# A message-passing layer on one core: the edge loop re-ordered into waves of two groups, with the dense stage inside it and the residual sum of the output stage on TensorE

### What is the reference?

```python
up0 = h0 @ W_up0
up1 = jnp.einsum('ncx,cd->ndx', h1, W_up1)
r = jax.nn.silu(edge_rbf @ M1)
r = jax.nn.silu(r @ M2)
r = jax.nn.silu(r @ M3)
tpw = (r @ M4).reshape(-1, 4, C)
x0 = up0[snd]
x1 = up1[snd]
m0e = tpw[:, 0] * x0 * sh0[:, None] + tpw[:, 3] * jnp.einsum('ecx,ex->ec', x1, sh1) * inv3
m1e = tpw[:, 1][:, :, None] * x0[:, :, None] * sh1[:, None, :] + tpw[:, 2][:, :, None] * x1 * sh0[:, None, None]
msg0 = jax.ops.segment_sum(m0e, rcv, num_segments=n)
msg1 = jax.ops.segment_sum(m1e, rcv, num_segments=n)
# dense stage: A = msg @ W_lin; B0, B1 = polynomials of A0 and |A1|^2; o = B @ WB + h @ Wsc
# norm: n0, n1 = o normalised over all nodes
# output: layernorm(x + concat(n0, n1)), per node
```

### What was edited?

The loop runs in waves: in wave w TensorE works on four pairs of groups at once. It makes the third layer of pair w+1, the folds of pair w-2, the second layer of pair w+2, the first segment sum of pair w-1, the first layer of pair w+3, the first radial of pair w, then the second segment sum and the second radial. The sums and the folds have a buffer for each group of a pair. Gathers are made by pairs: eight in a row once the pair two before has been multiplied and summed. Edge data (sender indices, harmonics) come by small DMAs for each four groups, where they were loaded whole before, and ScalarE's copies of the indices go.

The dense stage moves into the loop: every fourth wave, three iterations of eight groups behind, one chunk of 128 nodes is taken through it with ten matmuls on TensorE, and the same polynomial on ScalarE and VectorE; only the last chunk comes after the loop. The sums for the norm are taken chunk by chunk as well. In the output stage two of the four components are added on TensorE (o times a diagonal matrix plus x times the identity, into one accumulation), the other two on GpSimd after VectorE scaled o. A second pass over all edges is made if a group reaches back into nodes whose chunk was already taken; before, only if a window overflowed.

```diff
-LAST_I = GROUPS // U - 1
+PAIRS = -(-USED // 2)
+UN = 8
+LAG = 3
+WAVES = UN // 2
+AHEAD = 6
+NC = UN * 8
+ITERATIONS = USED // UN
+HALF_TILES = UN // 2 * G
 TILES = GROUPS * G
+LAST_TILES = TILES - ITERATIONS * UN * G
 HALF = -(-N // (2 * P)) * P
 NODES = 2 * HALF
-CH = 200
-CHUNKS = HALF // CH
+CHUNKS = -(-N // (2 * NC))
...
+def layers_before(w):
+
+    return min(w * 3 + AHEAD, PAIRS * 3 - 1) if isinstance(w, int) else w * 3 + AHEAD
...
+def run(engine, wave):
+
+    for i in range(LAG):
+        for q in range(WAVES):
+            wave(i, q)
+    with engine.Fori(LAG, ITERATIONS - 1) as i:
+        for q in range(WAVES):
+            wave(i, q)
+    for w in range((ITERATIONS - 1) * WAVES, PAIRS + 2):
+        wave(*divmod(w, WAVES))
...
+    node_ps = ctx.enter_context(nc.psum_tensor("node_ps", [P, 512], f32))
+    linear_part = node_ps[:, 0:COMP * NC].rearrange("p (k n) -> p k n", k=COMP)
+    output_part = node_ps[:, COMP * NC:2 * COMP * NC].rearrange("p (k n) -> p k n", k=COMP)
...
+                def copy_sums(j, complete):
+
+                    act.wait_ge(added, complete)
+                    if not first(j):
+                        act.wait_ge(a_ready, j)
+                    nc.scalar.activation(sums[:, :, :].rearrange("p h (s n) -> p h s n", s=2),
+                                         acc[:, :, bass.ds(j * (2 * NC), 2 * NC)].rearrange("p h (n s) -> p h s n", s=2),
+                                         ACT.Identity)\
+                      .then_inc(sums_copied, 1)
...
+                def wave(i, q):
+                    w = i * WAVES + q
+                    n = layers_before(w)
+                    if not first(w, 2):
+                        for r in range(2):
+                            if exists(w - 2, r):
+                                move((w - 2) * 2 + r, r)
+                    if to_come(w, 1):
+                        hidden(n, 2, w + 1, (q + 1) % 2)
+                    if to_come(w, 2):
+                        hidden(n + 1, 1, w + 2, q % 2)
+                    if not first(i, LAG):
+                        if q == 1:
+                            copy_sums(i - LAG, i * UN)
+                        if q == 2:
+                            copy_a(i - LAG)
+                            polynomials(i - LAG)
+                        if q == 3:
+                            copy_o(i - LAG)
+                            measure_o1(i - LAG)
+                    if to_come(w, 3):
+                        hidden(n + 2, 0, w + 3, (q + 1) % 2)
+
...
+                def gather(i, q):
+                    p = i * WAVES + q
+                    h, place = divmod(q, WAVES // 2)
+                    if not first(p, 2):
+                        pool.wait_ge(prod_ready, p * 2 - 2)
+
+                    if not first(p, 2):
+                        pool.wait_ge(summed, p * 2 - 2)
+                    if not first(i):
+                        pool.wait_ge(idx_loaded[h], i * 16)
+                    if not first(p, 2):
+                        pool.sem_inc(gather_gate, 1)
+                    indices = idx_first if first(i) else idx_t
+                    for r in range(2):
+                        if exists(p, r):
+                            ring = (2 * q + r) % U
+                            for t in range(G):
+                                column = (place * 2 + r) * G + t
+                                nc.gpsimd.indirect_dma_start(
+                                    out=xg[:, ring, t, :], out_offset=None, in_=up_table[:, :],
+                                    in_offset=bass.IndirectOffsetOnAxis(ap=indices[:, h, column:column + 1], axis=0))\
...
+                def wave(i, q):
+                    w = i * WAVES + q
+                    for r in range(2):
+                        if not first(w) and exists(w - 1, r):
+                            products(*((i, 2 * q - 2 + r) if q else (i - 1, UN - 2 + r)))
+                    for r in range(2):
+                        if not first(w, 2) and exists(w - 2, r):
+                            add((w - 2) * 2 + r, r)
+                    for r in range(2):
+                        if exists(w, r):
+                            onehots(w * 2 + r)
+                            harmonics(i, 2 * q + r)
+                    if not first(i, LAG):
+                        if q == 2:
+                            poly_start(i - LAG)
+                            poly_middle(i - LAG)
+                            poly_end(i - LAG)
+                        if q == 3:
+                            measure_o0(i - LAG)
 
...
+                def radial(w, q, r):
+
+                    g = w * 2 + r
+                    if r == 0:
+
...
+                def segment_sum(g, b):
+
                     pe.wait_ge(prod_ready, g + 1)
+                    if not first(g, 2):
+                        pe.wait_ge(moved, g - 1 if b % 2 else g)
+                    pe.wait_ge(shot_made, g + 1)
+                    pe.sem_inc(tile_gate, 1)
                     for part in range(2):
                         for tile, harmonic, quarter in SCHEDULE[part]:
...
-                def step(i, q, ahead=True, odd=True):
-                    b = 2 * q
-                    g = i * U + b
-                    next_pair = (i, 1) if q == 0 else (i + 1, 0)
-                    if ahead:
-                        layer(*next_pair, 0)
-                    radial(i, b)
-                    if ahead:
-                        layer(*next_pair, 1)
-                    if not first(g):
-                        folding(*preceding(i, b, 2))
-                        segment_sum(*preceding(i, b))
-                    if ahead:
-                        layer(*next_pair, 2)
-                    if odd:
-                        radial(i, b + 1)
-                    if not first(g):
-                        folding(*preceding(i, b))
-                    segment_sum(i, b)
...
+                def linear(j, last=False):
+
+                    pe.wait_ge(sums_copied, j + 1)
+                    if not last and not first(j):
+                        pe.wait_ge(o_copied, j)
+                    pe.sem_inc(tile_gate, 1)
+                    o = linear_ps(last)
+                    for weight, planes, comps in ((LIN0_LO, slice(0, 1), slice(0, 1)), (LIN1_LO, slice(1, 2), slice(2, 3)),
+                                                  (LIN1_HI, slice(0, 2), slice(1, 4, 2))):
+                        for s in range(2):
+                            done = nc.tensor.matmul(o[halves[s], comps, :], wts[:, weight, 0:C],
+                                                    sums[:, planes, s * NC:(s + 1) * NC], start=True, stop=True)
+                    done.then_inc(a_ready, 1)
+
+                def outputs(j, last=False):
+
+                    pe.wait_ge(b_ready, j + 1)
+                    if last:
+                        pe.wait_ge(x_last_loaded, 16)
+                    else:
+                        pe.wait_ge(x_loaded, j * 16 + 16)
+                    pe.sem_inc(tile_gate, 1)
+                    o = output_ps(last)
+                    for skip, update, comps in ((SC0D, WB0D, slice(0, 1)), (SC1D, WB1D, slice(1, COMP))):
+                        nc.tensor.matmul(o[:, comps, :], wts[:, skip, :], x_t[:, 1 if last else 0, comps, :],
+                                         start=True, stop=False)
+                        done = nc.tensor.matmul(o[:, comps, :], wts[:, update, :], basis[:, comps, :],
+                                                start=False, stop=True)
+                    done.then_inc(o_ready, 1)
+
+                def wave(i, q):
+                    w = i * WAVES + q
+                    n = layers_before(w)
+                    if to_come(w, 1):
+                        layer(n, 2, w + 1, (q + 1) % 2, None)
+                    for r in range(2):
+                        if not first(w, 2) and exists(w - 2, r):
+                            folding((w - 2) * 2 + r, r)
+                    if to_come(w, 2):
+                        layer(n + 1, 1, w + 2, q % 2, None)
+                    if not first(i, LAG):
+                        if q == 2:
+                            linear(i - LAG)
+                        if q == 3:
+                            outputs(i - LAG)
+                    for r in range(2):
+                        if not first(w) and exists(w - 1, r):
+                            segment_sum(w * 2 - 2 + r, (2 * q - 2 + r) % UN)
+                        if r == 0 and to_come(w, 3):
+                            layer(n + 2, 0, w + 3, (q + 1) % 2, i * (WAVES // 2) + (q + 3) // 2)
+                        if exists(w, r):
+                            radial(w, q, r)
+
+                for n, (kind, pair) in enumerate(FIRST_LAYERS):
+                    layer(n, kind, pair, pair % 2, pair // 2)
+                run(pe, wave)
+                linear(CHUNKS - 1, last=True)
+                outputs(CHUNKS - 1, last=True)
...
+            pe.wait_ge(diag_made, 1)
```

(198 more changed lines are left out.)

645 lines of the change are left out of this document (260 added, 385 removed).

### What does the profiler show before the change?

One profiled execution on the slowest core, in us unless ns is written; L12 is line 12 of the kernel. 1 busy time (PEld: TensorE's weight loads), 2 busy tenths in 40 slices (PEclk: granted clock), 3 DMA queues, 4 the chain that ended last, 5 costly groups with the idle time before them and its releaser, 6 DMA issues. The chain is left out here.

```text
span 3063.6 us, 58649 instructions
## 1 busy us (share of the span) xinstructions
PE 2377.4 (78%) x19773; PEld 1457.7 (48%) x19773; DVE 1530.1 (50%) x2769; ACT 637.0 (21%) x1659; POOL 1557.9 (51%) x1682
## 2 busy tenths in 40 slices
PE   6877777877777778777877777777877777788786
PEld 4544444444444444444444444444444444444474
DVE  3544544545455554444445455544445445444566
ACT  2111111111111111111111111111111111111157
POOL 4555555555555555555545555555555555455501
PEclk8887888877788887778778789897778888778896
DMA  7222222322222223222222322222223222222202
GB/s 280 81 79 80 79 79 76 102 80 76 79 77 77 84 81 98 76 74 79 78 74 80 101 76 83 77 85 73 78 75 100 75 79 78 74 78 80 78 3 84
DMA packets 99246, 256.35 MB, mean 84 GB/s; under 512 B 31203, under 2 KB 37693, under 8 KB 98589
## 3 DMA queue, kind: packets, MB, share of 16 engines
q0 software_dynamic: 78304, 211.78, 24.0%
q1 hardware_dynamic: 19340, 34.48, 3.4%
q10 hardware_dynamic: 1584, 9.86, 0.8%
HBM read 243.05 MB, written 12.95 MB: 84 GB/s over the span
## 5 line engine op out<-in xcount | busy, mean ns | idle before, releaser
L482 POOL DMA_INDIRECT xg<-up_table,idx x1612 | 1527.4, 948 | 1361.9 <-ACT idx L426 810.6
L604 PE MATMUL mlp_ps<-hid,wts 128*128 128x512 f32 x808 | 608.9, 842 | 433.3 <-ACT hid L436 292.9
L559 DVE TENSOR_TENSOR acc<-shared_ps,acc 128x64 f32 x403 | 90.7, 225 | 1384.7 <-PE shared_ps L651 1067.9
L637 PE MATMUL sum_ps<-prod,shot 128*32 128x128 f32 (+1 forms) x12896 | 721.5, 369 | 45.9 <-issue 39.4
L637 PEld LDWEIGHTS sum_ps<-prod,shot 128*32 128x32 f32 x12896 | 533.4, 132 | 114.6 <-issue 59.9
L444 ACT ACTIVATE quarters<-sum_ps 128x256 f32<-128x256 f32 x403 | 154.8, 384 | 1887.3 <-remote 1581.7
L618 PE MATMUL radial_ps<-m,r 64*128 64x256 f32 x3224 | 514.5, 431 | 19.9 <-issue 19.0
L618 PEld LDWEIGHTS radial_ps<-m,r 64*128 64x128 f32 x3224 | 307.2, 201 | 413.1 <-issue 390.9
L651 PEld LDWEIGHTS shared_ps<-fold,quarters 128*128 128x128 f32 x1612 | 284.8, 233 | 357.5 <-issue 355.2
L604 PEld LDWEIGHTS mlp_ps<-hid,wts 128*128 128x128 f32 x808 | 161.7, 247 | 598.5 <-ACT hid L436 356.6
L651 PE MATMUL shared_ps<-fold,quarters 128*128 128x32 f32 x1612 | 281.0, 303 | 132.6 <-ACT quarters L444 118.3
(11 more groups left out here) (108 smaller groups left out, 572.5 us busy)
## 6 DMA issues: line engine op xcount, KB each, us to landing
xg<-up_table,idx POOLq DMA_INDIRECT x1612
rbf_t<-in_rbf SPq DMA_DIRECT2D x200, 64.0 KB
xin<-in_x_pairs SPq DMA_DIRECT2D x10, 640.0 KB, 9.1
up_table<-up_out ACTq DMA_DIRECT2D x10, 640.0 KB, 8.1
x_all<-in_x_sets SPq DMA_DIRECT2D x4, 1600.0 KB
out<-res SPq DMA_DIRECT2D x48, 128.0 KB, 1.7
sh_all<-in_sh ACTq DMA_DIRECT2D x1, 3232.0 KB
dst_i<-in_dst SPq DMA_DIRECT2D x1, 808.0 KB, 6.0
```

The source lines that it names most:

```text
L482: nc.gpsimd.indirect_dma_start(out=xg[:, b, t, :], out_offset=None, in_=up_table[:, :], in_offset=bass.IndirectOffsetOnAxis(ap=idx[:, b, t ...
L604: last = nc.tensor.matmul(mlp_ps[:, :], wts[:, M2D + n - 1, :], hid[:, n - 1, :], start=True, stop=True)
L637: last = nc.tensor.matmul(o, shot[:, b, tile, harmonic, :], terms, start=(tile, harmonic, quarter) in STARTS, stop=(tile, harmonic, quarte ...
```

### How long did it take before?

| | before |
|---|---|
| median time | 3054.36 us |
| time of the profiled execution | 3065.41 us |
| its span | 3063.6 us |
| TensorE busy (PE) | 2377.4 us, 78% |
| VectorE busy (DVE) | 1530.1 us, 50% |
| GpSimd busy (POOL) | 1557.9 us, 51% |
| ScalarE busy (ACT) | 637.0 us, 21% |
| mean granted clock of TensorE | 0.816 of full speed |

### Faster or slower?

Slower: a run takes 7.3% more time than it did.

The changed kernel takes 3275.5 us (median of 10 runs, 3268.72 to 3282.32) where the kernel before took 3054.81 us (median of 10): a ratio of 1.0729, 95% interval 1.0703 to 1.0754. It is 7.3% slower.

| us | before | after | difference |
|---|---|---|---|
| up to the first product | 59.5 | 73.5 | +14.0 |
| first to last product | 2863.2 (14.24 a pair) | 3126.2 (15.55 a pair) | +263.0 |
| behind the last product | 140.9 | 75.5 | -65.4 |

A forecast was written before the change was run, and what follows sets the result against it. The prediction took TensorE's own chain, with its waits for ScalarE in the three layers, to bound the kernel. 3054 - 747 (loop) - 75 (dense stage after it) + 20 (output stage, start) = 2252, given as 2260 us, range 2150 to 2480.

The forecast's parts named there:

- What was said to bound the loop: In the loop, TensorE's own chain with waits for ScalarE in the three layers: 14.2 us a pair, TensorE busy 11.1.
- What TensorE needs for a pair: In the loop at full clock, layers, radials through segment sums, and sums need 9.2 us; 9.6 with the dense stage.
- That GpSimd would end last: In the loop, eight gathers 1.24 us apart make 9.9 us a pair; with gate and jitter 10.5, 747 us off.
- The clock: In the loop, TensorE's clock would come close to the dense stage's 1.00, from a mean of 0.81.
- The end: After the loop, the dense stage of about 90 us would go but for some 15 us: 75 us off.
- The slower rival: In the loop, waits between engines leave TensorE at half clock: 17 us a pair, about 3530 us; chance of slower 0.04.

### Why was the prediction wrong?

**The main cause.** While GpSimd issues indirect gathers one behind the other, 1.25 us apart, TensorE is held up: its signals come microseconds late, and in the changed kernel, with eight gathers in a row, its weight loads after some microseconds start only 0.71 us apart. This hold, not the order of the matmuls, set the time of a pair of groups in both kernels. With the gathers left out the changed kernel took 1964.8 us and the kernel before 1968.8 us, with TensorE busy 993 and 997 of 1000 us at clock 1.00; with them they took 3275.5 and 3054.8 us. (Some of that gap, about 1 us a pair by an estimate, is GpSimd's own time, since eight gathers 1.25 us apart take 10.0 us; with the hold a pair took 15.55 and 14.24 us.) The waves therefore had nothing to win: without the dense stage among them a pair took 14.33 us, against 14.24 us in the old order. And the dense stage, moved from a stretch without gathers into the loop, came under the hold: it cost 246 us there (1.22 us a pair, against 0.40 us a pair when no gathers were made), while the stretch behind the loop gave back only 65 us. 246 us for the dense stage, 17 us for the waves, 14 us at the start, less 65 us at the end, is the 212 us between the two profiled spans. The split between the dense stage and the waves comes from runs on two chips, on which the kernel before took 3054.8 and 3081.4 us, and is good to some tens of microseconds; 17 us is within that.

**What was said to bound the loop: wrong, and the step that failed.** The prediction read TensorE's idle time as waits for ScalarE's SiLU in the chain of three layers, since the trace named the SiLU as what ended a wait of 2.93 us. But that SiLU had itself been waiting for a signal of TensorE that came 3.3 us late: its layer ended at 1521.59 us, the SiLU started at 1524.93 us. In the old order without gathers no matmul waits for a SiLU (from 1000 to 1500 us the trace shows no wait of the matmuls at all), and a pair takes 8.77 us instead of 14.24. So the chain of the three layers cost next to nothing that a new order could win: without gathers the waves that hold no dense work took 8.69 us. The hint was on the page of before: ScalarE stood idle 1887 us ahead of its copies of the sums, with "remote" for 1582 us of it. On a single core that word can name no other core; it says that no instruction's end lay close enough to the signal.

**What TensorE needs for a pair: right.** 9.2 us from the trace's unbroken runs, 9.6 us with the dense stage, were forecast; without gathers the changed kernel took 9.03 us a pair, dense stage included.

**That GpSimd would end last, with 9.9 us of gathers and 10.5 us in all a pair: the wrong price of the right engine.** A pair took 15.55 us. The busy time and the step of its gathers were counted, not what they do to TensorE. With the gathers in unbroken runs of eight the hold lasted until about 11.6 us after the first, and the matmuls left over from it, at half clock, came on top: the next eight wait for the end of a segment sum among them.

**The clock: cause and effect the wrong way round.** The prediction expected full clock from an unbroken order. In the changed kernel's wave at 1512 us TensorE was busy at clock 1.00 until the hold left it next to idle, the clock fell to 0.50 during the hold, and the matmuls behind it ran at 0.50 (a segment sum 2.36 us instead of 1.30); the mean stayed 0.81. Without gathers it was 1.00 in either order.

**The end: nearly right.** 75 us were to come off behind the loop, 65 us did.

**The slower rival named the clock, not the hold.** It had TensorE at half clock throughout, 17 us a pair and 3530 us (by the forecast's own terms 17 us a pair gives about 3565 us). The kernel was slower, by 7.3%, but by another way.

**What makes the hold.** In the changed kernel, plain loads of the same bytes, from SyncE or from GpSimd's own queue, gave 1964.7 and 1963.6 us, so neither the traffic nor the queue does it. Gathers of fixed rows in order gave 3377.2 us (on a chip on which the kernel before took 3160.3 us), so the scattered rows do not. With every second gather replaced by a plain load the time was 1969.0 us, and with all gathers kept but 2.06 us apart the sums' signals were at most 0.91 us late (though the time was then 3567.5 us, since eight such gathers take 16.5 us). So the hold comes from indirect gathers that follow each other at 1.25 us, and at 1.86 and 2.06 us it is gone. Bursts of eight and of seven had their last late signal at 11.6 and 10.1 us, about 1.44 us for each gather. If it is a backlog that each gather adds to, nothing would pile up at a step near there; that is worked out, and no run tried it.

**What stays open.** That something piles up is not shown. The gathers themselves don't queue: in the changed kernel from 1000 to 2000 us the packets of the eighth gather of a burst begin 1.65 us and end 2.40 us after its issue, as those of the first do. The eighth gather's rows are thus in about 11.2 us after the first gather, shortly before the last late signal, so a hold that lasts as long as gathers at this pace are under way would fit as well. Nor is it shown by what path it reaches TensorE. It is not the signals of all engines: in the same trace ScalarE's signals behind its copies of the sums are never over 0.01 us late. The Trainium skill, on the page SBUF — State Buffer, section "SBUF: two separate sides", has engine and DMA accesses to SBUF on separate ports that cannot slow each other. The runs with plain loads agree with it (1964.7 us with them, 1964.8 us without any); the runs with gathers show a hold that this rule does not cover, and none of them shows that it arises at SBUF.

### What carries over to other kernels?

When an engine's next user stands idle with a releaser that the profile cannot name, compare the end of the work it waits for with its own start: a gap of microseconds there is a late signal, and here re-ordering the matmuls did not help. Leave the suspected traffic out before building a new order: here that alone took the kernel before from 3054.8 to 1968.8 us and the changed one from 3275.5 to 1964.8 us. Keep indirect gathers from following each other at once beside a dense TensorE stream (a plain load between each two cleared it here, at 1.86 us from one gather to the next), and do not move matmuls from a quiet stretch under them.

### What did the runs show of the hardware that was not expected?

- Indirect gathers of 128 rows of 1 KB, 1.25 us apart, hold TensorE up; GpSimd's plain loads of the same size, one each 0.55 us or so, do not (4.30 us for eight).
- The hold shows first as late signals (up to 7.3 us for a segment sum), while matmuls are still recorded as starting at full pace, and only then as single instructions 0.71 us apart, at a granted clock that is still 1.00.
